# Choosing the rows of three batches inside the first stage of a gated block on Trainium2

## What was changed

The rank units of the first three batches are taken four to a step, in steps 25 to 30; step 31, which has the last product, and step 32 have none. The constants for the choice are made and the facts of the first 24 tiles split on GpSimd in steps 25 and 26. The first two weight blocks and the small constants are loaded from step 25 on, and the first weight block is rounded in step 31. Batches 0, 1 and 2 are marked at the ends of steps 28, 30 and 31 (batch 0 ahead of the units of step 28), placed on TensorE in steps 29, 31 and 32, and located in steps 31 and 32. `choose_rows` keeps the last batch's units and choice, all gathers, and the norm and turning; its reciprocal root is now taken of the found rows alone, on GpSimd. The score becomes a fourth entry of the facts, and three rows' buffers and six of attention's lie where the early choice's buffers were.

```diff
...
+def set_consts(pool, nc, g):
+    B, T, D = g.x.shape
+    NT = T // P
+    c, S = g.choose, g.choose.S
+    pool.memset(c.ones[:, :], 1.0).then_inc(S["consts"], 1)
+    pool.memset(c.half_neg[:, :], -0.5).then_inc(S["consts"], 1)
+    pool.iota(c.place[:, :], [[1, K_SEL]], base=1, channel_multiplier=0, allow_small_or_imprecise_dtypes=True).then_inc(S["consts"], 1)
+    pool.iota(c.facts[:, 0, :], [[0, B * NT]], base=0, channel_multiplier=1, allow_small_or_imprecise_dtypes=True).then_inc(S["consts"], 1)
+    pool.iota(c.facts[:, 1, :].rearrange("p (b c) -> p b c", b=B), [[0, B], [P, NT]], base=0, channel_multiplier=0,
+              allow_small_or_imprecise_dtypes=True).then_inc(S["consts"], 1)
+    pool.iota(c.batch_first[:, :], [[T, B]], base=0, channel_multiplier=0, allow_small_or_imprecise_dtypes=True).then_inc(S["consts"], 1)
+    pool.memset(g.causal[:, :], 0.0).then_inc(S["consts"], 1)
+    pool.wait_ge(S["consts"], CONSTS - 1)
+    pool.affine_select(out=c.after[:, :], in_=c.ones[:, :P], compare_op=ALU.is_gt, fill=0.0, base=0,
+                       pattern=[[1, P]], channel_multiplier=-1).then_inc(S["consts"], 1)
+    pool.affine_select(out=g.causal[:, :], in_=g.causal[:, :], compare_op=ALU.is_ge, fill=MASKED, base=0,
+                       pattern=[[-1, P]], channel_multiplier=1).then_inc(S["facts_set"], 1)
+
+
+def split_facts(pool, g, part, tiles):
+
+
+    c, S = g.choose, g.choose.S
+    pieces = [c.facts[:, 2 + n * N_FACTS:2 + (n + 1) * N_FACTS, tiles] for n in range(3)]
+    rest = g.token_facts
+    for n in range(2):
+        pool.tensor_copy(pieces[n], rest[:, :, tiles]).then_inc(S["pieces_ready"], 1)
+        pool.wait_ge(S["pieces_ready"], part * 5 + 2 * n + 1)
+        pool.tensor_tensor(c.rest[n][:, :, tiles], rest[:, :, tiles], pieces[n], ALU.subtract).then_inc(S["pieces_ready"], 1)
+        pool.wait_ge(S["pieces_ready"], part * 5 + 2 * n + 2)
+        rest = c.rest[n]
+    pool.tensor_copy(pieces[2], rest[:, :, tiles]).then_inc(S["pieces_ready"], 1)
+
+
+def mark_chosen(dve, g, b):
+    c, S = g.choose, g.choose.S
+    dve.tensor_reduce(c.rank[:, b, :], g.ranks[:, b, :, :], AX, ALU.add).then_inc(S["ranked"], 1)
+    dve.wait_ge(S["ranked"], b + 1)
+    dve.tensor_scalar(c.chosen[:, b, :], c.rank[:, b, :], float(K_SEL), None, ALU.is_lt).then_inc(S["chosen"], 1)
+
+
+def make_one_hot(dve, g, b, ps_place):
+    c, S = g.choose, g.choose.S
+    NT = g.NT
+    dve.wait_ge(S["placed"], b + 1)
+    dve.scalar_tensor_tensor(c.place_at[:, b, :], ps_place[:, :NT], 1.0, c.chosen[:, b, :], ALU.add, ALU.mult).then_inc(S["place_at"], 1)
+    dve.wait_ge(S["place_at"], b + 1)
+    if b >= 2:
+        dve.wait_ge(S["located"], b - 1)
+    dve.tensor_tensor(c.one_hot[b % 2][:, :, :], c.place[:, :].unsqueeze(1).broadcast_to([P, NT, K_SEL]),
+                      c.place_at[:, b, :].unsqueeze(2).broadcast_to([P, NT, K_SEL]), ALU.is_equal).then_inc(S["hot"], 1)
+
+
+def read_found(dve, g, b, ps_facts):
+    c, S = g.choose, g.choose.S
+    here = slice(b, b + 1)
+    dve.wait_ge(S["located"], b + 1)
+    dve.tensor_reduce(c.pos[:, here], ps_facts[:, 0:2], AX, ALU.add).then_inc(S["pos_found"], 1)
+    dve.tensor_reduce(c.found[:, b, :], ps_facts[:, 2:FACTS].rearrange("p (i n) -> p n i", i=3), AX, ALU.add).then_inc(S["row_found"], 1)
+    dve.wait_ge(S["pos_found"], b + 1)
+    dve.tensor_tensor(g.idx[:, here], c.pos[:, here], c.batch_first[:, here], ALU.add).then_inc(S["idx_found"], 1)
+
+
+def place_rows(pe, g, b, ps_place):
+    c, S = g.choose, g.choose.S
+    NT = g.NT
+    pe.wait_ge(S["consts"], CONSTS)
+    pe.wait_ge(S["chosen"], b + 1)
+    if b:
+        pe.wait_ge(S["place_at"], b)
+    pe.matmul(ps_place[:, :NT], c.after[:, :], c.chosen[:, b, :], start=True, stop=False)
+    for t in range(NT - 1):
+        last = pe.matmul(ps_place[:, t + 1:NT], c.ones[:, :P], c.chosen[:, b, t:t + 1].broadcast_to([P, NT - 1 - t]),
+                         start=False, stop=t == NT - 2)
+    last.then_inc(S["placed"], 1)
+
+
+def locate_rows(pe, g, b, ps_facts, ready):
+    c, S = g.choose, g.choose.S
+    NT = g.NT
+    pe.wait_ge(S["pieces_ready"], ready)
+    pe.wait_ge(S["hot"], b + 1)
+    if b:
+        pe.wait_ge(S["row_found"], b)
+    for t in range(NT):
+        last = pe.matmul(ps_facts[:, 0:FACTS], c.one_hot[b % 2][:, t, :], c.facts[:, :, b * NT + t], start=t == 0, stop=t == NT - 1)
+    last.then_inc(S["located"], 1)
 
 
 def gated_cross_attention(nc, ctx, g):
...
@@ -156,16 +301,17 @@
 
         RANKING = TILES - NT
         RANKED = B - 1
-        PER_STEP = RANKED * NT // NT
+        PER_STEP = 4
         SPREAD_AT = {RANKING + b * NT // PER_STEP: b for b in range(RANKED)}
         SPREAD_AT[TILES + 1] = B - 1
+        CHOSEN_IN = {TILES - 4: 0, TILES - 2: 1, TILES - 1: 2}
         score_rows = [(c_ahead, c_in[0])[b % 2] for b in range(B)]
         spare = c_in[1][:, :].bitcast(BF16)
         above = (c_q[:, :], spare[:, :T])
         tie = spare[:, T:T + P]
 
         def ranked_in(r):
-            return range((r - RANKING - 1) * PER_STEP, (r - RANKING) * PER_STEP) if RANKING < r <= TILES else ()
+            return range((r - RANKING - 1) * PER_STEP, (r - RANKING) * PER_STEP) if RANKING < r < TILES - 1 else ()
 
         def is_tile(t):
             return 0 <= t < TILES
@@ -208,6 +354,19 @@
...
+                    sp.wait_ge(S["products"], RANKING)
+                    for m in range(2):
+                        g.weights.load(sp, m, m, qkv_block(g, 0, m))
+                    sp.dma_start(c.ln1[:, :], g.ln1_w.unsqueeze(0).broadcast_to([P, D])).then_inc(c.S["consts_in"], 16)
+                    sp.dma_start(g.freq_col[:, :], g.freq.unsqueeze(1)).then_inc(c.S["consts_in"], 16)
+                    row = 0
+                    for vector in (g.bq, g.bk, g.bv, g.ln2_w):
+                        n = vector.shape[0] // P
+                        sp.dma_start(c.column_rows[row:row + n, :], vector.rearrange("(h p) -> h p", p=P)).then_inc(c.S["consts_in"], 16)
+                        row += n
 
                 for c in range(RESIDENT):
                     load_ctx(c)
...
+                sp.wait_ge(g.choose.S["consts_in"], 16 * 6)
 
             @block.gpsimd
...
@@ -303,6 +465,14 @@
                         pool.tensor_tensor(blocks(c_slot(c)[:, :]), blocks(c_slot(c)[:, :]), spread(of_tile(c_inv, c)), ALU.mult).then_inc(S["c_units"], 1)
                     if closes_group(r + 7):
                         row_stats(r + 7)
+                    if r == RANKING + 1:
+                        pool.wait_ge(S["products"], RANKING)
+                        set_consts(pool, nc, g)
+                    if r == RANKING + 2:
+                        pool.wait_ge(S["batch_scored"], RANKED)
+                        split_facts(pool, g, 0, slice(0, RANKING))
+                    if r == TILES - 1:
+                        g.weights.round_lo(pool, 0, 0)
 
             @block.vector
             def _(dve):
@@ -377,7 +547,18 @@
                         if c:
                             dve.wait_ge(S["c_turned"], c)
                         dve.scalar_tensor_tensor(c_q[:, :], mag[:, :], SUBNORMAL, c_slot(c)[:, :], ALU.max, ALU.subtract).then_inc(S["c_rounded"], 1)
+                    if r == TILES - 4:
+                        dve.wait_ge(S["counted"], NT)
+                        mark_chosen(dve, g, 0)
+                    if r == TILES - 2:
+                        make_one_hot(dve, g, 0, ps_place)
                     rank(ranked_in(r)[:2])
+                    if r == TILES - 1:
+                        read_found(dve, g, 0, ps_facts)
+                        make_one_hot(dve, g, 1, ps_place)
+                    if r == TILES:
+                        make_one_hot(dve, g, 2, ps_place)
+                        read_found(dve, g, 1, ps_facts)
                     if closes_group(r + 13):
                         scales_of_tiles((r + 13) // GROUP)
...
@@ -412,7 +593,12 @@
                         batch = slice(r - NT, r)
                         dve.wait_ge(S["x1_rstd"], r)
                         dve.wait_ge(S["scored"], r)
-                        dve.tensor_tensor(g.scores[:, batch], g.scores[:, batch], g.token_facts[:, RSTD, batch], ALU.mult).then_inc(S["batch_scored"], 1)
+                        if r == TILES:
+                            read_found(dve, g, 2, ps_facts)
+                        dve.tensor_tensor(g.token_facts[:, SCORE, batch], g.token_facts[:, SCORE, batch], g.token_facts[:, RSTD, batch], ALU.mult).then_inc(S["batch_scored"], 1)
+                    if r > TILES - 4 and r in CHOSEN_IN:
+                        dve.wait_ge(S["counted"], (CHOSEN_IN[r] + 1) * NT)
+                        mark_chosen(dve, g, CHOSEN_IN[r])
 
             @block.scalar
...
@@ -463,7 +649,8 @@
                         act.activation(mag[:, :], c_slot(c)[:, :], ACT.Abs, scale=ROUND).then_inc(S["c_magnitude"], 1)
                     if is_tile(r + 8):
                         lay(r + 8, c_shi, w_hi, "w_hi_ready")
```

(150 more changed lines are left out.)

130 lines of the change are left out of this document (34 added, 96 removed).

## The computation

```python
x = x + tanh(g_xattn) * L0_xattn(layernorm(x), ctx_2048)      # both sides rounded to fp8 by blocks, 1024x1024x1024 products per batch
h = layernorm(x)
scores = einsum('btd,d->bt', h, w_router)
_, idx = top_k(scores, 128); idx = sort(idx)                   # per batch
sel = h[b, idx]; sel_scores = scores[b, idx]                   # 512 rows in all
# rms norm * ln1_w, q/k/v with rotary positions idx, causal attention over the 512 rows, wo,
# rms norm * ln2_w, silu MLP of width 4096
gated = sigmoid(sel_scores) * processed + (1 - sigmoid(sel_scores)) * sel
x = x + tanh(g_ffn) * h.at[b, idx].set(gated)
```

## Baseline

| | us |
|---|---|
| median of 3 runs (lowest, highest) | 1498.57 (1498.27, 1499.91) |
| the profiled execution's own time | 1497.43 |
| its span in the trace | 1495.7 |
| TensorE busy | 1348.0 (90% of the span) |
| VectorE busy | 960.8 (64%) |
| ScalarE busy | 720.3 (48%) |
| GpSimd busy | 650.3 (43%) |

### Its profile

How to read it: one execution, slowest core, us unless ns; L and a number is a source line. 1 busy time by engine, 2 the same in 40 slices (tenths; PEclk the granted TensorE clock), 3 DMA queues, 4 the chain that set the end, 5 groups by cost and what they waited for, 6 DMA issues and landing times. The chain is left out here.

```text
span 1495.7 us, 19427 instructions
## 1 busy us (share of the span) xinstructions
PE 1348.0 (90%) x6486; PEld 1103.0 (74%) x6487; DVE 960.8 (64%) x1410; ACT 720.3 (48%) x1370; POOL 650.3 (43%) x436
## 2 busy tenths in 40 slices
PE   1299999999998169999999899999999999999997
PEld 0288777778776147777777788888888888888886
DVE  7989999999787677777777524265563256145312
ACT  4889999999677444444444332242322122122210
POOL 3457777776543322222222344344443434344442
PEclk9999999999999589999999999999999999999999
DMA  5667676765432422222222063333333343333331
GB/s 197 211 197 250 234 247 241 247 218 182 155 127 99 141 71 57 57 57 57 56 56 56 19 193 99 85 85 98 99 90 107 84 112 84 104 93 96 101 84 57
DMA packets 179711, 183.28 MB, mean 123 GB/s; under 512 B 6040, under 2 KB 153536, under 8 KB 179648
## 3 DMA queue, kind: packets, MB, share of 16 engines
q1 hardware_dynamic: 177344, 174.11, 37.6%
q0 software_dynamic: 2304, 8.39, 1.6%
HBM read 146.82 MB, written 35.65 MB: 122 GB/s over the span
## 5 line engine op out<-in xcount | busy, mean ns | idle before, releaser
L638 POOL TENSOR_TENSOR w_rest<-w_staged,w_top 128x2048 fp32r<-128x2048 f32 x72 | 331.8, 4609 | 582.1 <-ACT w_top L634 582.1
L634 ACT ACTIVATE w_top<-w_staged 128x2048 fp32r<-128x2048 f32 x72 | 137.8, 1913 | 232.8 <-PE ps_d L1538 124.0
L602 PE MATMUL ps_o<-w_hi,a_hi 128*128 128x512 f32 x512 | 203.9, 398 | 3.4 <-issue 3.0
L602 PE MATMUL ps_o<-w_hi,a_lo 128*128 128x512 f32 x512 | 204.0, 398 | 0.0
L602 PE MATMUL ps_o<-w_lo,a_hi 128*128 128x512 f32 x512 | 200.7, 392 | 0.0
L1511 DVE TENSOR_TENSOR o_lo<-act_t,o_hi 128x512 f32 x32 | 142.8, 4462 | 36.3 <-ACT o_hi L1455 36.3
L602 PEld LDWEIGHTS ps_o<-w_hi,a_hi 128*128 128x128 f32 x512 | 96.7, 189 | 25.2 <-issue 6.9
L1198 PE MATMUL ps_proj<-h_hi,w_top 128*128 128x512 f32 x256 | 107.2, 419 | 6.5 <-DVE w_rot L1120 5.8
L602 PEld LDWEIGHTS ps_o<-w_hi,a_lo 128*128 128x128 f32 x512 | 96.4, 188 | 20.1
L602 PEld LDWEIGHTS ps_o<-w_lo,a_hi 128*128 128x128 f32 x512 | 96.7, 189 | 19.0
L1518 DVE TENSOR_TENSOR x_t<-x_t,ps_d 128x512 f32 x32 | 22.0, 687 | 133.3 <-PE ps_d L1538 133.3
(11 more groups left out here) (288 smaller groups left out, 3097.2 us busy)
## 6 DMA issues: line engine op xcount, KB each, us to landing
x_ring<-in_x_dram SPq DMA_DIRECT2D x32, 512.0 KB, 5.6
x_ahead<-in_x_dram SPq DMA_DIRECT2D x32, 512.0 KB, 3.3
hidden_dram<-x SPq DMA_DIRECT2D x32, 512.0 KB, 4.3
out_dram<-x SPq DMA_DIRECT2D x32, 512.0 KB, 3.8
w_staged<-in_L_ffn_w_gate_dram SPq DMA_DIRECT2D x32, 512.0 KB, 4.3
w_staged<-in_L_ffn_w_up_dram SPq DMA_DIRECT2D x32, 512.0 KB, 5.5
w_staged<-in_L_ffn_w_down_dram SPq DMA_DIRECT2D x32, 512.0 KB, 4.5
c_ahead<-in_ctx_dram SPq DMA_DIRECT2D x26, 512.0 KB, 5.5
```

What stands on the lines that cost most here:

```text
L602: last = pe.matmul(ps_o[i][:, cols], left[i][:, k, :], right[w][:, k, cols], start=n % (3 * KB) == 0, stop=n % (3 * KB) == 3 * KB - 1)
L634: act.activation(self.hi[slot][:, :, :], self.staged[slot][:, :, :], ACT.Copy).then_inc(self.hi_ready, 1)
L638: pool.tensor_tensor(self.lo[slot][:, :, :], self.staged[slot][:, :, :], self.hi[slot][:, :, :].bitcast(F32), ALU.subtract).then_inc(self. ...
```

## A guess before measuring

The stretch between first stage and attention, where TensorE mostly waits on VectorE's comparisons, choice, gathers and turning, was taken as what matters: 1498.6 - 19 + 5 = 1484.6, said as 1484 us, range 1477 to 1491.

## On the chip

The kernel now needs 1.4% more time.

The changed kernel takes 1520.04 us (median of 4 runs, 1519.31 to 1520.79) against 1499.24 us before: a ratio of 1.0138 with a 95% interval of 1.0122 to 1.0154. It is slower by 20.8 us where 14.6 us less were forecast.

A forecast was written before the change was run, and what follows sets the result against it.

The forecast's parts named there:

- The gain between the stages: Block boundary to attention, 47.6 us: 13 us from the earlier choice, 5 us from gathers, centring and turning; 19 with the boundary.
- The 1 us of an earlier boundary: End of first stage: boundary about 1 us earlier, since no rank units stand between last product and last scores.
- The loss in the first stage: Steps 25 to 30: a fourth unit lengthens the rounding-to-turned-x loop, about 4 us; loads and constants in step 25, 1.
- The prediction's strongest way to the other side: Last eight steps: VectorE, ScalarE and load queue too full, 2.5 us each, 20 in all, near 1500 us; slower overall 0.03.

## Afterwards

### Why the prediction was wrong: the gain was there, and two losses ate it

The prediction was 1484 us, made of 19 us gained between the first stage and attention, 5 us lost in the first stage, and nothing anywhere else. Measured were 1520 us. By the two profiled executions: 19.7 us gained there, 24.0 us lost in the first stage (2.0 of them in steps that the change leaves alone), and 19.1 us lost from attention on.

**The gain between the stages came, by the mechanism named.** The prediction took the choice of three batches out of a stretch of 47.6 us and expected 18 us from it, and 1 us from an earlier boundary. From boundary to attention 26.7 us were left, a gain of 20.9: the last batch's choice stood 10.8 us behind the boundary where about 11 were said, and the centring (mean off, weight on) of one batch's rows, which had taken 3.60 us, took 1.28. The 1 us of an earlier boundary failed: the boundary came 12.3 us behind VectorE's read of the last product instead of 11.0. GpSimd was then in the 4.54 us rounding of the first weight block and took up the last tile's mean after it; with that rounding and the late loads put back into the later block the boundary came 9.9 us behind that read.

**The loss in the first stage was mis-sized: 22 us in steps 26 to 31 instead of 5.** The step was: a fourth rank unit (the comparisons of 128 scores with those of their batch) adds 1.2 to 1.4 us to the loop from VectorE's rounding to TensorE's turned tile, in five steps, and the loads add 1. The loop was named rightly, but not what came on top of it:
- The order of ScalarE's program. VectorE has two buffers for its comparisons. Its fourth unit needs the one freed by the count of the second, and this count stood behind a copy for which ScalarE waits 3.3 us. With three units nothing waited for it. Moving that count ahead of the copy took 4.7 and 4.8 us off steps 26 and 28 and 6.2 us off the kernel (1513.8 against 1520.0 us).
- The load queue. Ten late loads took 8.5 us to issue, and the store and load of x behind them left late; ScalarE waited 4.6 us. Issued four steps later they held up a store instead (6.3 us on ScalarE), and the kernel stayed at 1519.9 us. Put back behind the first stage, with the rounding, they left steps 25 to 31 3.8 us shorter, but the block behind paid 5.7 us for the roundings, and the kernel took 1518.3 us, no gain clear of the noise. With the count moved ahead as well they matter more in the stage: step 27 took 21.6 us with them there and 16.0 without.
- Step 31. It has no rank units, and took 15.6 us to its last product instead of 10.7. TensorE's small place and lookup matmuls stand inside it. Before the second placing TensorE waited 2.2 us until VectorE, behind its last rank units, had marked that batch, and the granted clock of the 11 us behind the wait was 0.84. With the late loads and the rounding put back the wait was the same, but the clock behind it stayed at 1.00 and the step took 14.0 us: 1.6 us are the clock. With count order, loads and distance all put right it was 15.6 us again, at 0.84. The prediction had no term for this step. No run moved the placing, so that the wait's 2.2 us would be saved is read from the trace and not shown.

With distance, count order and loads put right together the kernel took 1492.4 us, a ratio of 0.9949 (0.9929 to 0.9968). So the early choice is worth something, but less than half of what was forecast. What was left of the loss was 6.0 us in steps 25 to 30, where about 4 were expected of the fourth unit (2.4 us of it more waiting for the turned x, 8.3 against 5.9 us, and stretches at a granted clock of 0.89), and 5.0 us in step 31. No run took the fourth unit out, so its own share of the 6.0 us stays open.

The prediction's strongest way to the other side was a first stage 20 us longer because VectorE, ScalarE and the load queue are too full, at 1500 us. In size this happened too: with the distance put right the changed kernel took 1500.5 us. But no even 2.5 us a step: steps 26 to 28 and 31 took all of it, and a large part came from one count's place in a program and from one burst of loads.

### What to carry to other kernels

Where a diff moves buffers, compare the time of one untouched matmul stage first: if its products start at another interval at the same granted clock, suspect the addresses, and test it with a few unused bytes. When work is put into a full pipeline, check for each new instruction what frees its buffer and where that stands in the other engine's program, and what stands behind new transfers in their queue; adding up the durations misses both. A saving on the critical path is safe only if the stage that takes the work has slack on the chain that feeds TensorE, since a wait there can be paid a second time at the lower clock (here 2.2 us more of waiting made a step 4.7 us longer).

### What the runs showed of the hardware

- A 128x512 fp32r product with its own weight load started every 226.67 ns where the two operands lay 32768 or 48128 bytes apart in a partition, and every 233.33 ns at 48320 or 32960: 3% of every product, with no wait in the profile. The busy time of the engine stays 100% of the stretch, and only the count in it tells (442 against 430 in 100 us).
- Ten transfers on one queue, five of them of 512 KB, took 8.5 us to issue, up to 1.68 us each, where the store of 512 KB ahead of them took 0.34 us.
- TensorE's wait of 4.0 us in step 26 was followed by 9 us at a granted clock of 0.62; in the kernel before waits of up to 1.8 us in the same steps left it at 1.00. One and the same wait of 2.2 us in step 31 was followed by 11 us at 0.84 in the changed kernel and left the clock at 1.00 with the late loads and the rounding put back.
